# A two-layer interaction tower with its prediction head: on-chip places for the last chunk's weights, an earlier er load, and relu on two engines

**Trace summary.** The page is one execution under the profiler, slowest core; times in us unless marked ns, Lnnn a source line. Parts: engine busy times, 40 slices in busy tenths (PEclk is TensorE's granted clock), DMA queues, the critical chain, the costliest instruction groups (busy, mean ns, idle before and its releaser), DMA issues.

```text
span 2909.4 us, 103325 instructions
## 1 busy us (share of the span) xinstructions
PE 2620.9 (90%) x42256; PEld 2067.8 (71%) x42256; DVE 1973.9 (68%) x1919; ACT 1700.7 (58%) x2243; POOL 2349.9 (81%) x1444
## 2 busy tenths in 40 slices
PE   0668989889999999999999999999999999999977
PEld 0546767667777777777777777777777777777745
DVE  1356767667777777767777677677778777777630
ACT  1346666656666666666666666665666666666521
POOL 6859999978888899988888899887888888888600
PEclk9989999999999999999999999999999999999979
DMA  3321111121222222222222222222222222222222
GB/s 89 88 61 53 51 54 52 53 64 52 56 63 69 62 75 61 71 78 68 71 71 66 68 68 64 65 67 78 75 65 70 76 63 71 71 65 73 70 81 91
DMA packets 207020, 197.02 MB, mean 68 GB/s; under 512 B 52281, under 2 KB 205497, under 8 KB 206938
## 3 DMA queue, kind: packets, MB, share of 16 engines
q1 hardware_dynamic: 201818, 193.26, 23.8%
q0 software_dynamic: 5120, 2.63, 0.6%
HBM read 141.48 MB, written 62.03 MB: 70 GB/s over the span
## 4 chain that ended last, share of the span: by engine, by line
PE 43%; POOL 19%; issue 11%; DVE 9%; DMA 8%; ACT 6%; SPq 4%; ACTq 0%; DVEq 0%; POOLq 0%
PE pO L863 10%; PE pF L838 9%; PE pSX L886 6%; PE pSX L819 6%; DVE ex L542 5%; PE pF L790 5%; POOL x L439 4%; POOL pair L431 4%; DMA er<-e_rows 3%; POOL x L436 3%; POOL x L446 3%; ACT ex L664 2%; POOL stage L380 2%; DVE sum L513 2%; PE pR L874 2%
## 5 line engine op out<-in xcount | busy, mean ns | idle before, releaser
L664 ACT ACTIVATE ex<-pF 128x1600 f32<-128x1600 f32 x640 | 967.3, 1511 | 659.0 <-PE pF L838 658.4
L542 DVE TENSOR_TENSOR ex<-ex,pR 128x2000 f32<-128x2000 f32 x512 | 1121.5, 2232 | 131.5 <-PE pR L874 86.5
L838 PE MATMUL pF<-xphi,wphi 32*128 32x200 f32 x10240 | 619.4, 356 | 78.2 <-ACT ex L664 56.0
L863 PE MATMUL pO<-cw_sb,x0T 124*128 124x200 f32 (+1 forms) x3328 | 634.9, 342 | 1.5 <-ACT x0T L651 1.5
L863 PEld LDWEIGHTS pO<-cw_sb,x0T 124*128 124x128 f32 (+1 forms) x3328 | 556.6, 191 | 62.5 <-issue 60.3
L838 PEld LDWEIGHTS pF<-xphi,wphi 32*128 32x128 f32 x10240 | 422.8, 185 | 236.2 <-ACT ex L664 104.1
L527 DVE RECIPROCAL rec<-pSX 128x200 f32<-128x200 f32 x128 | 180.2, 1408 | 564.6 <-PE pSX L819 564.6
L431 POOL TENSOR_TENSOR pair<-ex 128x1600 f32<-128x1600 f32 x128 | 460.4, 3597 | 23.7 <-ACT ex L664 23.7
L439 POOL TENSOR_TENSOR x<-x,abc 128x1600 f32<-128x1600 f32 x128 | 462.6, 3614 | 10.0
L886 PE MATMUL pSX<-ex,vsel 128*32 128x200 f32 x8192 | 443.6, 335 | 0.6 <-DVE ex L542 0.6
L446 POOL TENSOR_TENSOR x<-abc 128x1600 f32<-128x1600 f32 x128 | 368.4, 2878 | 51.4 <-PE pF L790 45.2
(11 more groups left out here) (87 smaller groups left out, 2532.7 us busy)
## 6 DMA issues: line engine op xcount, KB each, us to landing
rec_bc<-r_rows SPq DMA_DIRECT2D x254, 200.0 KB
c_rows<-c SPq DMA_DIRECT2D x256, 100.0 KB
u<-c_rows SPq DMA_DIRECT2D x128, 200.0 KB, 2.4
cwq<-cw_b SPq DMA_DIRECT2D x96, 195.3 KB
x_scratch<-xsum SPq DMA_DIRECT2D x128, 125.0 KB, 2.7
xq<-x_scratch SPq DMA_DIRECT2D x96, 125.0 KB
r_rows<-rec SPq DMA_DIRECT2D x127, 50.0 KB, 1.9
ex<-cw_b SPq DMA_DIRECT2D x32, 195.3 KB
```

The costliest lines, as they stand in the source:

```text
L542: dve.tensor_tensor(ex[:, u, b, :, :], ex[:, u, b, :, :], pR[:, b % 2, 0:KH * G].unsqueeze(1).to_broadcast([P, Q, KH * G]), ALU.mult).then ...
L664: nc.scalar.activation(ex[:, u, :, r, :], pF[:, :, 0:KH * G], ACT.Exp).then_inc(s["exp_made"], 1)
L838: ins = pe.matmul(pF[:, b, h * G:(h + 1) * G], wphi[K * b:K * b + K, u, n:n + P], xphi[K * b:K * b + K, u, h * G:(h + 1) * G], start=True, ...
L863: ins = pe.matmul(pO[:, 0:G], x0T[0:n, ch, :], cw0_sb[0:n, ch, :], start=(ch == 0), stop=(ch == NCH - 1))
```

**Old kernel.**

| what | us |
|---|---|
| time, median of three runs (2911.3 to 2914.14) | 2912.59 |
| profiled execution: its own time | 2911.25 |
| profiled execution: span in the profile | 2909.4 |
| PE (TensorE) busy | 2620.9 (90%) |
| GpSimd busy | 2349.9 (81%) |
| VectorE busy | 1973.9 (68%) |
| ScalarE busy | 1700.7 (58%) |
| GpSimd idle ahead of abc, released by the er load | 259.0 |

**Task.**

```python
# B, F0, K = 512, 40, 32; two layers of 200 outputs
for wq, wk, wv, cw in params:
    x0_wk = inputs * wk
    x0_wv = inputs * wv
    xi_wq = res * wq
    phi = einsum('bfk,bgk->bkfg', x0_wk, xi_wq)
    alpha = softmax(phi, axis=2)
    x = alpha * transpose(x0_wv, (0, 2, 1))[:, :, :, None]
    out = einsum('bkc,cj->bjk', x.reshape(B, K, -1), cw[0])
    outs.append(out); res = out
z = concatenate(outs, axis=1).sum(axis=-1)            # 512 x 400
h = concatenate([z, dense_ctx], axis=1)               # 512 x 416
h = maximum(h @ W_top1 + b_top1, 0)                   # 512
h = maximum(h @ W_top2 + b_top2, 0)                   # 256
y = h @ W_top3                                        # 512 x 1
```

**Patch.** Places for the weights, their issue, the drain, relu, er.

The ring goes. Buffers that are free by then (ekf, e2, x0, cw0_sb, x0T) give places to 22 of the last chunk's 32 weight blocks, which GpSimd issues in turns 124 to 127; the other 10 go to ex[:, 1] and are issued behind the last sum. All of x of the last chunk has its place in ex[:, 0]: SyncE loads the first 124 rows in 32 transfers, and GpSimd loads the last quad's four rows behind the last spill, which ScalarE issues. The two turns behind the last quad become a function drain, which puts the z0 products of the head between the normalizations; the dense features join z0's rows (a contraction over 116). Of the head's relus, ScalarE keeps the even parts and VectorE takes the odd ones. In every turn, SyncE issues the er load ahead of the ea load and the c stores.

```diff
-RING = 12
+EARLY = 22
...
-        z0T = sb("z0T", [H, 2, B])
+        z0T = sb("z0T", [H + NDENSE, 2, B])
...
-        ring = ex[:, 0].rearrange("p b q x -> p (b q x)")[:, 0:RING * (XW + 2 * G)].rearrange(
-            "p (r x) -> p r x", r=RING)
+        last_x = ex[:, 0].rearrange("p b q x -> p (b q x)")[:, 0:XB * XW].rearrange("p (i x) -> p i x", x=XW)
+        n = 2 * G
+        last_cw = [v[0:DEEP, i * n + d:(i + 1) * n + d].rearrange("p (u j) -> p u j", j=G) for v, d, m in (
+            (ekf[:].rearrange("p k f -> p (k f)"), 0, 3), (e2[:].rearrange("p h f k -> p (h f k)"), 0, 3),
+            (x0[:].rearrange("p u c -> p (u c)"), 0, 8), (cw0_sb[:].rearrange("p c j -> p (c j)"), 0, 6),
+            (x0T[:].rearrange("p c b -> p (c b)"), 4 * P, 2),
+            (ex[:, 1].rearrange("p b q x -> p (b q x)"), 0, XB - EARLY)) for i in range(m)]
...
@@ SyncE, every turn @@
+                if live(t + 5):
+                    load_er(t + 5)
                 if live(t + 3):
                     load_ea(t + 3)
                 if live(t + 2):
                     store_c(t + 2)
-                if live(t + 5):
-                    load_er(t + 5)
                 if live(t + 2):
                     load_u(t + 2)
...
@@ SyncE, the tail @@
-            sp.wait_ge(s["x_summed"], QUADS - 1)
-            for i in range(RING):
-                load_ring(i, "cw")
-            turn(QUADS, 0, 2)
-            sp.wait_ge(s["spilled"], 16 * QUADS)
-            for i in range(RING):
-                load_ring(i, "x")
-            for i in range(RING, XB):
-                load_ring(i, "cw")
-                load_ring(i, "x")
+            load_block(QUADS + 1, 2)
+            load_cw(QUADS + 1, 2)
+            sp.wait_ge(s["x_summed"], QUADS - 1)
+            sp.wait_ge(s["spilled"], 16 * (QUADS - 1))
+            for i in range(XB):
+                sp.dma_start(last_x[0:P - NB, i, :], x_out[i, (CHUNKS - 1) * P:B - NB, :]).then_inc(x_loaded[i // 4], 16)
...
@@ GpSimd @@
+            def load_early(t):
...
+                for i in {124: range(0, 3), 125: range(3, 6), 126: range(6, 14), 127: range(14, EARLY)}[t]:
+                    pool.dma_start(last_cw[i], cw1_b[i]).then_inc(s["early_loaded"], 16)
+
+            def load_late():
+
+                pool.wait_ge(s["spilled"], 16 * QUADS)
+                pool.dma_start(last_x[P - NB:, :, :], x_out[:, B - NB:, :].rearrange("i b x -> b i x")
+                               ).then_inc(s["last_rows"], 16)
+                pool.wait_ge(s["x_summed"], QUADS)
+                for i in range(EARLY, XB):
+                    pool.dma_start(last_cw[i], cw1_b[i]).then_inc(late_loaded[(i - EARLY) // 2], 16)
...
@@ VectorE, behind its part of the last loop @@
+            for c in range(1, N1 // P, 2):
+                dve.wait_ge(s["h1_made"], c + 1)
+                dve.tensor_scalar(h1T[:, c, :], pF[:, c, :], b1_sb[:, c:c + 1], 0.0, ALU.add, ALU.max
+                                  ).then_inc(s["h1_kept_dve"], 1)
...
@@ ScalarE, turn: the last spill @@
+                if last_quad(t - 1):
+                    act.wait_ge(s["xsum_kept"], QUADS)
+                    act.dma_start(x_out[:, B - NB:, :], xsum[:]).then_inc(s["spilled"], 16)
...
@@ TensorE @@
+            def top1_z0(parts):
+
+                pe.wait_ge(s["z0_kept"], QUADS)
+                pe.wait_ge(s["dense_moved"], 16)
+                top1(0, z0T[:, 0, :], parts, first=True)
+                top1(1, z0T[0:H, 1, :], parts)
...
+            def drain(t, u):
+
+                turn_step(t)
+                sums_of(t - 1, 1 - u, Q - 1)
+                contract(t)
+                spread_rec(t - 1, 0)
+                clear_x()
+                top1_z0((0, 1))
+                spread_rec(t - 1, 1)
+                xsum_of(t - 1, 1 - u, 0)
+                xsum_of(t - 1, 1 - u, 1)
+                turn_step(t + 1)
+                contract(t + 1)
+                xsum_of(t - 1, 1 - u, 2)
+                top1_z0((2,))
+                xsum_of(t - 1, 1 - u, 3)
...
-            top1(0, z0T[:, 0, :], first=True)
-            top1(1, z0T[:, 1, :])
-            top1(4, denseT[:])
+            top1_z0((3,))
...
-            pe.wait_ge(s["h1_kept"], 4)
-            for c in range(N2 // P):
-                for r in range(N1 // P):
+            for r in range(N1 // P):
+                pe.wait_ge(s["h1_kept_dve" if r % 2 else "h1_kept"], r // 2 + 1)
+                for c in range(N2 // P):
```

More of the change, by code:

```diff
@@ L57, with run_turns @@
 FETCHED = {c: end for _, end, c, _ in LOOPS if c is not None}
-def run_turns(engine, turn, prepare, unrolled=False):
+def run_turns(engine, turn, prepare, unrolled=False, drain=None):
     for t in range(-5, 2):
@@ L74, in run_turns @@
             prepare(fetched)
-    for t in range(124, QUADS + 2):
+    for t in range(124, QUADS if drain else QUADS + 2):
         turn(t, t % 2, None, 2)
+    if drain:
+        drain(QUADS, 0)
 def cin_tower(nc, ids, tables, dense, wa, wq1, wd, cw0, cw1, w1, b1, w2, b2, w3, consts, x_scratch, out):
@@ L146, in cin_tower @@
         z1 = sb("z1", [P, CHUNKS, G])
-        z0T = sb("z0T", [H, 2, B])
+        z0T = sb("z0T", [H + NDENSE, 2, B])
         z1T = sb("z1T", [H, 2, B])
-        w1_sb = sb("w1_sb", [H, 5, N1])
+        w1_sb = sb("w1_sb", [H + NDENSE, 4, N1])
         w2_sb = sb("w2_sb", [P, N1 // P, N2])
@@ L159, in cin_tower @@
         gath = ex[:, 1].rearrange("p b q x -> p (b q x)")[:, 0:F * K]
-        ring = ex[:, 0].rearrange("p b q x -> p (b q x)")[:, 0:RING * (XW + 2 * G)].rearrange(
-            "p (r x) -> p r x", r=RING)
+        last_x = ex[:, 0].rearrange("p b q x -> p (b q x)")[:, 0:XB * XW].rearrange("p (i x) -> p i x", x=XW)
[5 more added lines that the diff above has]
+            (ex[:, 1].rearrange("p b q x -> p (b q x)"), 0, XB - EARLY)) for i in range(m)]
         xT = x0T[0:DEEP, 0:4, :].rearrange("p (a c) b -> p a (c b)", a=2)
-        h1T = x0[:].rearrange("p a b -> p (a b)")[:, 0:N1 // P * B].rearrange("p (c b) -> p c b", b=B)
-        h2T = wphi[:].rearrange("p a b -> p (a b)")[:, 0:N2 // P * B].rearrange("p (c b) -> p c b", b=B)
+        h1T = wphi[:].rearrange("p a b -> p (a b)")[:, 0:N1 // P * B].rearrange("p (c b) -> p c b", b=B)
+        h2T = pair[:].rearrange("p b x -> p (b x)")[:, 0:N2 // P * B].rearrange("p (c b) -> p c b", b=B)
         pF = psum("pF", [P, NB, 512])
@@ L179, in cin_tower @@
             phi_made exp_made pair_made sums_made rec_made rec_spread rec_stored rec_copied mult_made x_summed xsum_kept spilled
-            step_loaded step_turned step_kept step_made z1_added
+            step_loaded step_turned step_kept step_made z1_added early_loaded last_rows dense_moved
             last_turned last_act last_dve last_made last_kept z1_turned z1_kept
-            dense_turned dense_kept h1_made h1_kept h2_made h2_kept y_made y_kept y_stored"""
+            dense_turned dense_kept h1_made h1_kept h1_kept_dve h2_made h2_kept h2_kept_dve y_made y_kept y_stored"""
         s = {n: sem(n) for n in names.split()}
@@ L185, in cin_tower @@
         rec_loaded = [sem(f"rec_loaded_{j}") for j in range(2)]
-        ring_loaded = [sem(f"ring_loaded_{r}") for r in range(RING)]
+        x_loaded = [sem(f"x_loaded_{i}") for i in range(XB // 4)]
+        late_loaded = [sem(f"late_loaded_{i}") for i in range((XB - EARLY) // 2)]
         N_LOADS, N_TOP = 14, 7
@@ L216, in _ @@
             sp.dma_start(cw0_sb[0:TAIL0, NCH - 1, :], rows[whole:, :]).then_inc(s["cw0_turned"], 16)
-            for dst, src in ((w1_sb[:, 0:4, :], w1[0:4 * H, :].rearrange("(c p) j -> p c j", p=H)),
-                             (w1_sb[0:NDENSE, 4, :], w1[4 * H:, :]),
+            for dst, src in ((w1_sb[0:H, :, :], w1[0:4 * H, :].rearrange("(c p) j -> p c j", p=H)),
+                             (w1_sb[H:, 0, :], w1[4 * H:, :]),
                              (w2_sb[:], w2.rearrange("(c p) j -> p c j", p=P)),
@@ L333, in _ @@
             turn_cw1()
+            sp.wait_ge(s["dense_kept"], 1)
+            sp.dma_start(z0T[H:, 0, :], denseT[:]).then_inc(s["dense_moved"], 16)
             loop(1, 22, None)
@@ L474, in turn @@
                     scale_x0(t + 3, 1 - u)
+                if isinstance(t, int) and 124 <= t < QUADS:
+                    load_early(t)
+            def load_early(t):
+                if t == 124:
+                    pool.wait_ge(s["rows_stored"], 32 * CHUNKS)
+                    pool.wait_ge(s["e_turned"], CHUNKS)
+                    pool.wait_ge(s["cw1_turned"], 16 * 14)
+                if t == 126:
+                    pool.wait_ge(s["x0_turned"], 4 * QUADS)
+                    pool.wait_ge(s["out0_made"], QUADS)
+                for i in {124: range(0, 3), 125: range(3, 6), 126: range(6, 14), 127: range(14, EARLY)}[t]:
[7 more added lines that the diff above has]
+                    pool.dma_start(last_cw[i], cw1_b[i]).then_inc(late_loaded[(i - EARLY) // 2], 16)
             def prepare(c):
@@ L480, in _ @@
```

(71 more changed lines are left out.)

**Estimate beforehand.** Bounds: the tail, one serial chain, and the turns, paced by TensorE or its loop with GpSimd. Sum: 2912.6 - 42 (tail) - 2 (relu) - 16 (turns) + 3 (transfers) = 2855.6, say 2855 us; range 2832 to 2876.

**Effect.** Change in run time: -1.4%.

The changed kernel takes 2872.64 us, the median of four runs (2872.14 to 2874.51), against 2913.36 us in the same comparison, the median of four runs of the kernel before (2911.30 to 2919.16): a ratio of 0.9858, with a 95% interval of 0.9841 to 0.9875. It is 41 us, 1.4%, faster.

A forecast was written before the change was run, and what follows sets the result against it.

The forecast's parts named there:

- Tail: Behind the last quad's sum: weights mostly loaded early, last chunk's loop from near 2821.5 to near 2850.5, 42 us gained.
- The z0 products in the gaps of the normalization: In the tail: three quarters of the z0 products move into the gaps, leaving TensorE a last quarter of 2 us.
- Relu on two engines: In the head: two engines, and second-layer products starting behind the first relu, hide most of 2.43 us: 2 us gained.
- Turns: In the turns: the early er load saves about a quarter of TensorE's 60.9 us of waits for GpSimd's x0, 16 us.
- 3 us were set aside: In four turns: 22 transfers of 195 KB slow the reciprocals' round trips, 3 us lost.
- The way to slower: In SyncE's queue: er's wait delays each of 128 turns by 0.6 us, 77 against 44 gained, 2945 us; slower 0.02.

**Why the prediction was right in direction and range, and too large in its sum.**

The forecast was 57 us less, 2855 us, and the kernel took 2872.64 us, 41 us less. The main cause of the 41 us is the tail. From the sum of the last quad but one to the end it fell from 114.2 to 81.6 us, 32.6 of the 39.1 us between the two spans.

Half of these 32.6 us comes from loading the weight blocks before the last quad is done: with the places and the new order kept, but all 32 blocks issued behind the last sum, the kernel took 2889.9 us instead of 2872.6, and the last loop 48.9 us instead of 32.6. In that kernel the loop waited 0.64 us for weights and 13.8 us for x, whose loads the weights held up.

The other half is the loop's earlier start, 34.4 us behind the last sum before and 17.5 after. The place of the z0 products is no part of it: with all of them back behind the last sum, the loop started 18.2 us behind it. Between the kernel before and that one the traces differ by 16.2 us: TensorE no longer waits for the weight block of turn 129 (10.2 us from the last sum), does that turn's step ahead of the last sum (3.6 us), does the dense features within the z0 products (3.6 us), and does the rest of the z0 and z1 products in 2.5 us less, 1.8 of them in z0: before, its granted clock was 0.50 from 2821 to 2828, behind the long wait, and with z0 moved back it is 1.00 from 2804.9 to 2811.9. Against these 19.9 us stand 3.7 of a new wait, for the last quad's rows. That is read from traces: no run undid the block's order or the dense features' place alone.

Against the spans the forecast sum was too large by 57 - 39.1 = 17.9 us: 12.0 too much for the tail and 6.4 for the turns (16 - 3 forecast, 6.6 measured), less 0.5 too little for relu.

- Tail, forecast 42 us up to the end of the last loop; it took 2892.36 - 2795.23 = 97.1 us before and 2855.79 - 2788.66 = 67.1 after, 30 us. This is the step that failed, by its size. The forecast let TensorE start the last chunk's loop as soon as it was free, and asked only whether the weights were there, not when x would be. TensorE was free at 2815.0, as forecast when counted from the last sum but one (26.3 us behind it in both), and then waited 8.15 us for the last quad's four rows. Then the loop ran 32.6 us, not 32 steps of 0.90 us, 28.8: against the loop before, its start up to the fourth contraction took 1.8 us more (2823.16 to 2828.61 and 2845.40 to 2849.05), at a granted clock of 0.50 after the wait; the step that waited for the last x took 2.1 us instead of 0.9; the other 0.8 us are the loop's filling and emptying, which 32 times 0.90 leaves out.
- What was overlooked is the x traffic that the change made. Before, 12 loads of 128 rows used 8 to 9 tenths of the DMA engines; now 32 loads of 124 rows used 0.28 to 0.29 of them, at 93 to 99 GB/s, lasted to 2851, and stood in the way of the last rows. With 120 rows in each of these loads, and eight instead of four in the load of the last rows, they moved at 244 GB/s, the tail was 4.5 us shorter, and the kernel took 2865.8 us.
- The z0 products in the gaps of the normalization, counted as part of the 42 us, are worth nothing here: with all of them behind the last sum the kernel took 2872.2 us instead of 2872.6. TensorE only waits less for the last rows.
- Relu on two engines, forecast 2 us: from the loop's end to the end of the kernel it is 17.0 us before and 14.5 after, 2.5 us. No run took it alone.
- Turns, forecast 16 us for the earlier er load. With that load alone put back, the kernel took 7.1 us more (8.6 us up to the last sum but one in the traces), of which 5.6 us lie in turns 34 to 52 and 66 to 80, which fetch embeddings; the kernel before and the changed one differ there by 5.5 us. The rest, in both comparisons, lies at the start and where loops meet, where kernels with nothing changed nearby differ as much. The mechanism was right, that GpSimd's wait was mostly not TensorE's, but a quarter of TensorE's waits was too much: of 60.9 us only 3.5 went, since in a fetching turn the cycle of GpSimd's work and TensorE's transposes is 21.05 us with or without er, and in the others TensorE is busy for 0.99 of the turn's 20.0 us.
- 3 us were set aside for the 22 transfers in the last four turns. They cost nothing that shows: turns 125 and 126 took 19.65 + 18.33 = 38.0 us, against 18.45 + 19.48 = 37.9 in the kernel that issued all the weights behind the last sum.
- The way to slower, that the er load delays each turn's c stores, did not come: the turns in which TensorE is full took 20.0 us before and after.

**What to carry to other kernels.**

When a wait for one input of a loop is taken away, put the other inputs' arrival into the sum as well: bytes, the rate that the trace shows for transfers of that very shape, and what they share the DMA engines with. A wait that another engine's wait hides behind is worth only the difference, as with GpSimd's 216 us for er, of which the kernel got 5.6. And where the borders between loops move by a few microseconds from kernel to kernel, compare stages from a common event in the traces, not the totals alone.

**What the runs showed of the hardware that was not expected.**

The number of rows in a transfer set its rate: 128 rows 221 to 255 GB/s, 124 rows 93 to 99, 120 rows 244, in loads that SyncE issued, of 1000 bytes a row. Beside the measurement, the Trainium skill, "DMA: Bandwidth & Descriptors", section "Why a DMA increments its semaphore by 16 and not by 1", says that a transfer gets the largest number of engines up to 16 that divides the slowest dimension of both its sides. By that 124 rows go to 4 engines (0.25 of 16; the trace has 0.28) and 120 to 15 (0.94; the trace has 0.86): the traces agree.

TensorE's clock fell in short waits, or just behind them. After the wait of 8.15 us the granted clock was 0.50, the lower level of 1.2 GHz, from 2823.0 to 2826.4. In the kernel with 120 rows in a load TensorE waited 3.54 us, and its clock was 0.50 from 2820.0 to 2826.5, with three loop steps of 1.7 to 1.9 us instead of 0.90; its start up to the fourth contraction took 6.7 us where the changed kernel's took 5.5, so 1.2 us of the earlier start were given back. With the late weights held back as well the wait was 2.09 us: the clock was still 1.00 from 2821.0 to 2821.6, when the loop began, and 0.50 from 2823.0 to 2826.0, with TensorE busy throughout.
